# Two graph-attention layers on eight cores: query group 0 guarded in two parts of 16 key tiles

### What is the reference?

```python
def gat0(x, E, adj, W, a):                    # layer 0
    s, d = (x @ W) @ a[:64, 0], (E @ W) @ a[64:, 0]
    e = s[:, None] + d[None, :]
    e = where(e > 0, e, 0.2 * e)
    e = where(adj > 0, e, -9e15)
    return elu(softmax(e, axis=1) @ E + x)
x = layernorm(x + gat0(x, entities, adj, W0, a0))
x = layernorm(x + gat1(x, adj, W1, a1))       # layer 1: keys, values and queries from x; h' = softmax @ (x W1^T)
```

### Which lines change?

Query group 0 is treated as two parts, each with its own guard. Part -1 (`EARLY`) has key tiles 0 to 15, part 0 has tiles 16 to 31, and each has its own row u, its own accumulator and its own denominators. The early sums are copied out, and when part 0 is done both are added, the early ones multiplied by exp(u_0 - u_early). On GpSimd the sum over entities waits for VectorE's `z0_made`, and the load of group 2's edges follows that sum. VectorE makes 2 instead of 5 scores ahead of the first guard. The guard of group 1 moves to the end of group 0. All indices of guards shift by one (`nth(m)` is m + 2). The load of `nodes_T` for group 1 moves to the start.

```diff
-    TILES = (range(T), range(SPLIT), range(SPLIT, T))
+    EARLY, HEAD = -1, T // 2
+    AHEAD = 2
+    SUM_AT, ZERO_SUMS_AT, TURN_ZERO_AT, ZERO_U_AT = 0, 4, 8, 12
+    KEEP_NEXT_S_AT, KEEP_SUM_AT, KEEP_ZERO_AT, KEEP_ZERO_U_AT = 1, 3, 7, 14
+    EARLY_TURN_AT, EARLY_DEN_AT, NEXT_SUMS_AT = 20, 24, 28
...
         def guard_of(k):
             n, jt = divmod(k, T)
+            if n == 0 and jt < HEAD:
+                return EARLY
             return n if n < G or jt < SPLIT else LAST
+        def tiles_of(m):
+            if m <= 0:
+                return range(HEAD) if m == EARLY else range(HEAD, T)
+            return range(T) if m < FIRST else range(SPLIT) if m == FIRST else range(SPLIT, T)
...
             load_nodes_T(0)
             sp.dma_start(x[:, 0:GT, :], nodes[:, 0:GT, :]).then_inc(first_nodes_in, 16)
+            load_nodes_T(1)
             sp.wait_ge(chunk_in[0][CHUNKS - 1], 16)
             sp.dma_start(x[:, GT:NEAR * GT, :], nodes[:, GT:NEAR * GT, :]).then_inc(nodes_in, 16)
-            load_nodes_T(1)
...
+            def weigh_early():
+                here, rows = halves[:, 0:GT, :], early_room()
+                pool.wait_ge(attended_made, nth(EARLY))
+                pool.wait_ge(sum_kept, 1)
+                mine(pool.tensor_tensor(here, rows[:, :, 0:F], rows[:, :, F:], ALU.add))
+                pool.wait_ge(early_weight_made, 1)
+                mine(pool.tensor_tensor(here, here, wide(early_weight[:, :]), ALU.mult))
...
             pool.wait_ge(values_in, 16)
+            pool.wait_ge(z0_made, 1)
             add_values()
             load(2)
+            weigh_early()
...
+            def early_difference():
+                dve.wait_ge(dve_step, steps[0])
+                dve.tensor_tensor(early_weight[:, :], early_u[:, 1, :], early_u[:, 0, :], ALU.subtract
+                                  ).then_inc(early_weighed, 1)
...
-            make_turners()
             dve.wait_ge(primed, 1)
-            for k in range(BANKS):
+            for k in range(AHEAD):
                 score_step(k)
             dve.wait_ge(dve_step, steps[0])
-            for _ in guard(0):
+            for _ in guard(EARLY):
                 pass
...
+                if n == 0 and ZERO_GUARD_AT <= jt < EARLY_WEIGHT_AT:
+                    for _ in range(3):
+                        next(zero_guard, None)
+                if n == 1 and jt == NEXT_GUARD_AT:
+                    for _ in guard(1):
+                        pass
...
+            def beside_first(jt):
+                if jt == SUM_AT:
+                    sum_over_partitions()
+                if jt == ZERO_SUMS_AT:
+                    guard_sums(0)
+                if jt == TURN_ZERO_AT:
+                    turn_sums(guard_copy(0))
+                if jt == ZERO_U_AT:
+                    spread_u(0)
+                if jt == EARLY_TURN_AT:
+                    turn(EARLY)
+                if jt == EARLY_DEN_AT:
+                    turn_sums(den_copy(EARLY))
+                if jt == NEXT_SUMS_AT:
+                    for chunk in range(CHUNKS - 1):
+                        guard_sums(1, chunk=chunk)
+            def close_first():
+                guard_sums(1, chunk=CHUNKS - 1)
+                use(T - 4)
+                use(T - 3)
+                turn_sums(guard_copy(1))
+                use(T - 2)
+                use(T - 1)
+                count_quad(T - 2 * QUADS)
+                count_quad(T - QUADS)
+                turn(0)
+                spread_u(1)
...
-            for chunk in range(CHUNKS):
-                if chunk == CHUNKS - 1:
-                    keep_going(7)
-                guard_sums(0, chunk=chunk)
-            keep_going(4)
-            turn_sums(guard_copy(0))
-            keep_going(8)
-            spread_u(0)
+            keep_going(1)
+            guard_sums(EARLY)
+            keep_going(2)
+            turn_sums(guard_copy(EARLY))
+            keep_going(6)
+            spread_u(EARLY)
+            spread_s(1)
...
+                if k == T - 2 * QUADS:
+                    close_first()
```

More of the change, by code:

```diff
@@ L139, in two_attention_layers @@
         found = sb("found", [P, GT, WINDOWS], F32)
+        found_early = sb("found_early", [P, GT, WINDOWS], F32)
+        early_u = sb("early_u", [P, 2, GT], F32)
+        early_weight = sb("early_weight", [P, GT], F32)
+        early_den = sb("early_den", [P, GT], F32)
         logs = sb("logs", [P, GT, WINDOWS], F32)
@@ L297, in guard_bank, with s_bank @@
         def guard_bank(m):
-            return acc[m % 2] if m - 1 in LATE or m == LAST else sums
-        def row_bank(m):
-            return acc[1] if m == 0 else acc[m % 2]
+            return acc[m % 2] if m == 0 or m - 1 in LATE or m == LAST else sums
+        def s_bank(n):
+            return acc[(1, 0)[n]] if n < 2 else acc[n % 2]
         def guard_copy(m):
-            return m if m < 2 else 3 if m == 2 else m + 1 if m < FIRST else 10 if m == FIRST else 12
+            return (0, 1, 3, 5)[m + 1] if m < 3 else m + 3 if m < FIRST else 12 if m == FIRST else 14
         def den_copy(m):
-            return 2 if m == 0 else m + 3 if m < G - 1 else (11, 13, 14)[m - G + 1]
+            return (2, 4)[m + 1] if m <= 0 else m + 5 if m < G - 1 else (13, 15, 16)[m - G + 1]
         def sums_out(c):
-            return score[0] if c == 14 else acc[(0, 1, 0, 0, 1, 0, 1, 0, 1, 0, 0, 1, 1, 0)[c]]
+            return score[0] if c == 16 else acc[(0, 0, 1, 1, 0, 0, 1, 0, 1, 0, 1, 0, 0, 1, 1, 0)[c]]
         def rows_of(g):
@@ L456, in attend @@
                 steps[0] += 1
+                if g == 0:
+                    pool.wait_ge(pool_step, steps[0])
+                    mine(pool.tensor_tensor(tmp_b[:, :, :], tmp_b[:, :, :], halves[:, 0:GT, :],
+                                            ALU.add))
                 pool.wait_ge(den_made, g + 1)
@@ L651, in keep_sums @@
                 if guard is not None:
-                    act.wait_ge(guard_done, guard + 1)
+                    act.wait_ge(guard_done, nth(guard))
                     rows, at = guard_bank(guard), guard_copy(guard)
@@ L712, in keep_sum, with weigh_early @@
                 act.wait_ge(sum_done, 1)
-                nc.scalar.copy(value_sum[:, 0, :], acc[1][:, P:P + F]).then_inc(sum_kept, 1)
+                nc.scalar.copy(value_sum[:, 0, :], acc[0][:, P:P + F]).then_inc(sum_kept, 1)
+            def weigh_early():
+                act.wait_ge(early_weighed, 1)
+                nc.scalar.activation(early_weight[:, :], early_weight[:, :], ACT.Exp, scale=BIG
+                                     ).then_inc(early_weight_made, 1)
+            def beside_first(jt):
+                if jt == KEEP_NEXT_S_AT:
+                    keep_s(1)
+                if jt == KEEP_SUM_AT:
+                    keep_sum()
+                if jt == KEEP_ZERO_AT:
+                    keep_sums(guard=0)
+                if jt == KEEP_ZERO_U_AT:
+                    keep_u(0)
+                if jt == KEEP_EARLY_AT:
+                    keep_acc(EARLY)
+                if jt == KEEP_EARLY_DEN_AT:
+                    keep_sums(den=EARLY)
+                if jt == KEEP_EARLY_TURNED_AT:
+                    keep_attended(EARLY)
+                if jt == EARLY_EXP_AT:
+                    weigh_early()
             keep_s(0)
             make_weights0()
-            keep_sums(guard=0)
-            keep_u(0)
+            keep_sums(guard=EARLY)
+            keep_u(EARLY)
             for k in range(STEPS):
                 n, jt = divmod(k, T)
-                if n > 0 and jt == (TURN_AT if n < G else LAST_ACC_AT):
+                if n == 0:
+                    beside_first(jt)
+                if k == T:
+                    keep_sums(guard=1)
+                    keep_acc(0)
+                    keep_u(1)
+                if n > 1 and jt == (TURN_AT if n < G else LAST_ACC_AT):
                     keep_acc(n - 1)
@@ L728, in _ @@
                     keep_sums(guard=None if n in LATE else n + 1, den=n - 1)
-                if n in LATE and jt == (KEEP_SUMS_AT if n > 0 else KEEP_SECOND_AT):
+                if n > 0 and n in LATE and jt == KEEP_SUMS_AT:
                     keep_sums(guard=n + 1)
-                if n == 0 and jt == SUM_AT + QUADS:
-                    keep_sum()
                 if n >= 2 and jt == (WEIGHTS_AT if n < G else LAST_WEIGHTS_AT - 1):
@@ L757, in _ @@
                         keep_sum_T()
-                if (n < NEAR - 1 or n == G - 1) and jt == due(KEEP_S_AT, n):
+                if (n == NEAR - 2 or n == G - 1) and jt == due(KEEP_S_AT, n):
                     keep_s(n + 1)
@@ L761, in _ @@
                     keep_far_rows()
-                if n < G and jt == due(KEEP_U_AT, n):
+                if 0 < n < G and jt == due(KEEP_U_AT, n):
                     keep_u(n + 1)
@@ L864, in guard @@
             def guard(m):
-                layer, tiles = m // G, queries_at(min(m, G))
+                layer, tiles = max(m, 0) // G, queries_at(max(min(m, G), 0))
```

(97 more changed lines are left out.)

88 lines of the change are left out of this document (49 added, 39 removed).

### What does the profiler show before the change?

One profiled execution on the slowest core, in us unless ns is written; L12 is line 12 of the kernel. 1 busy time (PEld: TensorE's weight loads), 2 busy tenths in 40 slices (PEclk: granted clock), 3 DMA queues, 4 the chain that ended last, 5 costly groups with the idle time before them and its releaser, 6 DMA issues.

```text
span 347.3 us, 5674 instructions; the slowest of 8 cores (342.7 to 347.3 us)
## 1 busy us (share of the span) xinstructions
PE 309.8 (89%) x1948; PEld 91.0 (26%) x1948; DVE 279.1 (80%) x562; ACT 220.8 (64%) x435; POOL 141.0 (41%) x202
## 2 busy tenths in 40 slices
PE   3254779989999999999999999999999999999990
PEld 2011322322222222222222222223222222422340
DVE  2682268479988899989989998998999989889725
ACT  0020067638777678877867877786798777676730
POOL 8870000031133831864492286429227831724001
PEclk9999969989999999999999999999999999999997
DMA  8999999999999997699499789940000000000000
GB/s 174 182 166 165 183 188 172 175 189 172 176 169 170 166 175 131 120 177 166 93 164 173 147 123 169 161 96 2 1 3 0 0 2 0 2 2 0 2 0 15
DMA packets 6490, 37.95 MB, mean 109 GB/s; under 512 B 746, under 2 KB 1150, under 8 KB 2238
## 3 DMA queue, kind: packets, MB, share of 16 engines
q0 software_dynamic: 4608, 33.56, 57.0%
q1 hardware_dynamic: 1854, 4.04, 5.4%
HBM read 71.01 MB, written 0.14 MB: 205 GB/s over the span
## 4 chain that ended last, share of the span: by engine, by line
PE 59%; DVE 12%; issue 10%; DMA 10%; ACT 4%; POOL 4%; POOLq 0%; ACTq 0%; DVEq 0%
PE acc L1367 27%; PE sums L1380 13%; DMA edges<-in_adj_dram 10%; DVE score L951 9%; PE score L1346 8%; PE sums L1313 3%; ACT probs L601 2%; PE acc L1337 2%; POOL values L466 2%; PE acc L1313 1%; PE acc L1323 1%; PE acc L1401 1%; DVE logs L877 1%; POOL edges L394 1%; PE acc L1453 0%
## 5 line engine op out<-in xcount | busy, mean ns | idle before, releaser
L951 DVE SCALAR_TENSOR_TENSOR score<-s_row,nd_col,edges 128x512 f32<-128x512 f32 x288 | 225.0, 821 | 25.2 <-ACT probs L601 22.6
L601 ACT ACTIVATE probs<-score,d_col 128x512 f32<-128x512 f32 x288 | 182.6, 689 | 61.7 <-PE score L1346 61.7
L1367 PE MATMUL acc<-probs,values 128*64 128x512 f32 x576 | 142.1, 612 | 0.0
L1380 PE MATMUL sums<-probs,den_ones 128*9 128x512 f32 x576 | 71.0, 606 | 0.0
L1346 PE MATMUL score<-u_rows,ones_b 32*128 32x512 bf16 x288 | 51.1, 389 | 6.8 <-DVE score L951 5.2
L1367 PEld LDWEIGHTS acc<-probs,values 128*64 128x64 f32 x576 | 35.4, 137 | 59.4 <-issue 47.6
L394 POOL DMA_DIRECT2D edges<-in_adj_dram x32 | 18.0, 574 | 71.8 <-DVE score L951 71.0
L1346 PEld LDWEIGHTS score<-u_rows,ones_b 32*128 32x128 bf16 x288 | 12.9, 91 | 82.8 <-DVE score L951 59.2
L1313 PE MATMUL sums<-edges,guard_weights 128*8 128x512 bf16 x192 | 14.3, 419 | 8.0 <-DMA edges<-in_adj_dram 7.4
L660 ACT COPY sums_sb<-sums 128x512 f32<-128x512 f32 x11 | 6.5, 591 | 23.0 <-PE sums L1313 20.1
L1380 PEld LDWEIGHTS sums<-probs,den_ones 128*9 128x9 f32 x576 | 12.0, 90 | 29.8 <-issue 29.7
(11 more groups left out here) (211 smaller groups left out, 272.3 us busy)
## 6 DMA issues: line engine op xcount, KB each, us to landing
edges<-in_adj_dram POOLq DMA_DIRECT2D x32, 1024.0 KB, 27.5
s_row<-far_rows_dram SPq DMA_DIRECT2D x5, 256.0 KB, 5.9
values<-in_entities_dram SPq DMA_DIRECT2D x1, 1024.0 KB, 7.8
x<-in_nodes_dram SPq DMA_DIRECT2D x1, 640.0 KB, 18.1
nodes_T_sb<-in_nodes_T_dram SPq DMA_DIRECT2D x3, 128.0 KB, 12.2
x<-in_nodes_dram SPq DMA_DIRECT2D x1, 256.0 KB, 11.1
x<-in_nodes_dram SPq DMA_DIRECT2D x1, 128.0 KB, 18.9
out_dram<-values SPq DMA_DIRECT2D x1, 128.0 KB, 1.7
```

The costliest lines, as they stand in the source:

```text
L601: nc.scalar.activation(probs[:, k % PROBS, :], score[k % BANKS][:, :], ACT.Exp, bias=d_col[:, layer_of(n), jt:jt + 1], scale=BIG).then_inc ...
L951: dve.scalar_tensor_tensor(out=score[k % BANKS][:, :], in0=s_row[:, n % 2, :], scalar=nd8_col[:, layer_of(n), jt:jt + 1], in1=edges[:, edg ...
L1367: ins = pe.matmul(acc[m % 2][h:h + HALF, :], values[layer_of(n)][:, jt, :], probs[:, k % PROBS, :], start=k < first_step(m) + 2, stop=k >= ...
L1380: last = pe.matmul(sums[q * QUAD:q * QUAD + WINDOWS + 1, :], den_ones[:, :], probs[:, (b * QUADS + q) % PROBS, :], start=b * QUADS == firs ...
```

### What were the times without the change?

| | before |
|---|---|
| median of 3 runs | 348.79 us (346.94 to 348.92) |
| profiled execution, span of the slowest core (core 1) | 347.3 us |
| spans of the 8 cores | 342.7 to 347.3 us |
| TensorE matmul / VectorE / ScalarE / GpSimd busy | 89% / 80% / 64% / 41% |
| chain that ended last: TensorE / VectorE / DMA / issue | 59% / 12% / 10% / 10% |
| DMA engines' busy share until 120 us | 0.92 to 1.04 |

### What was predicted before the run?

The prediction took TensorE to set the end, with group 2's edges, landing at 90.2 us, limiting the gain: 348.8 - 5.1 + 1.7 + 0.7 = 346.1 us, or 344.4 if the clock holds; it took 345.7 us, range 342.8 to 348.6.

### Faster or slower?

New time over old: 0.995, so faster.

The changed kernel takes 346.67 us (median of 20 runs), the kernel before 348.39 us beside it: a ratio of 0.995, with a 95% interval of 0.9936 to 0.9964. It is 1.7 us faster. The profiled execution has its slowest core, core 5, at 343.9 us, and the cores lie at 341.4 to 343.9 us.

What follows compares the result with a forecast made beforehand.

Steps and rivals of the forecast that it cites:

- half the key tiles let the fills start near 32 us: Group 0's start: with 16 key tiles under their own guard, the chunk used at 23.1 us suffices; fills start 12 us earlier.
- TensorE sets the end: Whole kernel: TensorE, 89% busy, was taken as the engine that fixes the end.
- transfers which did not move would pass on only part of it: At group 2's sums: edges don't come earlier, so of the 12 us only 5.1 us can pass.
- the gate at group 2's edges: Step 16 of group 1: last chunk lands at 90.2 us; TensorE arrives at 86 to 89 us, stands 1 to 4.
- The gain of 5.1 us at this gate: Group 2's sums: from 95.3 us in the kernel before to the edges' landing at 90.2 us, 5.1 us gained.
- The 1.7 us for a low clock: TensorE after standing for group 2's edges: sixteen count matmuls take 3.59 instead of 1.91 us, 1.7 us lost.
- 0.7 us for the restart: Restarting the score chain after TensorE's stand for group 2's edges: about 0.7 us lost.
- The work added on TensorE: Transposes of early sums and of their denominators, one more guard turn and one more row spread: together about 2.5 us.
- The sum of 346.1 us: Whole kernel: 348.8 - 5.1 + 1.7 + 0.7 = 346.1 us; 344.4 if the clock holds.
- within 1%: Case of a time within 1% of the kernel before: chance 0.50, against 0.42 faster and 0.08 slower.
- The strongest way to the other side: Group 0's two extra guard chains stall TensorE and drop the clock; group 2's sums only near 100 us, about 353 us.

### Why the prediction came near in time and named the wrong transfer

The main cause: the first fill came 12.2 us earlier, but the end moved 2.0 us (mean of the eight cores), because a load that was not moved, the node rows of groups 3 to 7, still arrived at about 80 us. VectorE stood 1.9 to 3.4 us for it at step 10 of group 1 on every core, and the end followed 262.6 to 262.7 us after its arrival on each of them. With VectorE's work on these rows six steps later and nothing else changed, VectorE waited for them on no core, TensorE began group 2's sums at 88.9 us in the mean instead of 90.8, and the kernel took 344.69 us, 0.9906 of the kernel before, against 0.995 for the change as it is (measured apart). So this load held the end, but the sums came only 1.9 us earlier without it; of the 12.2 us some 8.3 us were lost elsewhere, ahead of these sums.

One time does not fit and stays open: with half of group 2's edges not loaded the kernel took 0.9915 of the kernel before, though VectorE still waited for the rows and group 2's sums began at 90.8 us as before that edit. 0.3 us of it lie behind these sums; the edit also let group 3's edges come 13 us earlier.

Step by step:

- That half the key tiles let the fills start near 32 us, 12 us earlier, was right: 30.1 us in the mean, 12.2 us earlier. That TensorE sets the end was right only in part: at the point that fixed it the chain ran through VectorE and a DMA.
- That transfers which did not move would pass on only part of it was right. The step that failed is the name of the transfer. The prediction put the gate at group 2's edges, at 90.2 us, and had TensorE reach them at 86 to 89 us and stand there 1 to 4 us. TensorE reached them at 89.4 to 91.9 us, about 0.8 to 1.7 us after they had landed, and stood nowhere. They were the next limit, just behind: without one of their four chunks the ratio was 0.9941, against 0.9961 for the changed kernel beside it, intervals overlapping. With the work on the rows later TensorE stood 0.48 us for them on one core, and on two cores 0.6 and 1.0 us for the last chunk of group 3's edges, at 115 us: a third limit that the prediction did not name.
- The gain of 5.1 us at this gate was sized on core 1, the slowest core of that execution, where the kernel before began group 2's sums at 95.3 us. In the mean they began at 92.8 us, 2.9 us after the edges landed. The gate that held left 2.0 us: 1.5 us for which the rows had lain unread in the kernel before, 0.4 us by which they landed earlier, and 0.1 us behind them.
- The 1.7 us for a low clock and 0.7 us for the restart were put behind the gate, as losses that the kernel before did not have. They occurred ahead of it: at the start of group 1 eight `use` matmuls took 3.28 us where 1.94 us is usual, and the fills waited for VectorE one by one. The clock loss was no new one either: in the kernel before sixteen `count` matmuls took 3.0 to 3.6 us instead of 1.91 us near 72 us on four of the eight cores, and the mean granted clock of the eight cores is 0.972 before and 0.969 after. Bringing group 1's guard forward made its first `use` 2.2 us earlier and gained nothing (0.9984): VectorE stood longer for the rows, 4.9 instead of 3.0 us on core 1, and on six cores the clock fell again behind them. So in the execution of the change that was profiled with the result these terms cost nothing at the end; in a second one a clock loss behind the rows cost 0.8 us on two of the eight cores.
- The work added on TensorE was read well, 2.5 us against 0.66 + 0.40 + 0.66 + 0.66 = 2.4 us in the trace, but stands in no term of the sum. It lies ahead of the gate, between the first `use` and group 1.
- The sum of 346.1 us and the forecast of 345.7 us lie 0.6 and 1.0 us from the measured 346.67 us, the range held it, and within 1% was the likeliest case. That is partly luck: a gain that was too large met losses that belonged elsewhere.
- The strongest way to the other side, stalls of the two extra guard chains up to 100 us, did not come: TensorE was at group 2's sums by 91.9 us. But most of the 12.2 us was lost in stalls all the same. By the first `use` 3.6 us were gone (on core 5 TensorE stood 2.78 us for group 0's last chunk there); by the first `use` of group 1 another 3.0 us; by group 2's sums another 3.6 us. Of the last at most 2.1 us belong to the node rows and group 2's edges: with the work on the rows later and half of these edges not loaded the sums began at 88.6 us instead of 90.8 us.

What the prediction could have seen: in the kernel before the rows were issued at 62.55 us on core 1 and landed 18.1 us later, at 80.7 us, and VectorE began on them at 84.6 us there and at 79.9 us on the fastest core. Over the eight cores the rows lay unread for 0.0 to 4.0 us, 1.5 us in the mean, and group 2's edges for 1.3 to 5.1 us, 2.9 us in the mean; on every core the rows had less. A larger gain had to meet this load first, ahead of group 2's edges.

The 640 KB took 18.9 us beside other traffic; no run loaded them alone, so what they would take without it is not shown. From 60 to 80 us the DMA engines were busy all the time (share 1.00 to 1.04, 164 to 191 GB/s). From 61.8 to 81.3 us on core 5 SyncE's queue, with the rows and the 128 KB issued just ahead of them, moved 0.79 MB in 224 packets, and GpSimd's queue, with the edges, 2.72 MB in 370: 23% of the bytes for SyncE's queue, with mean packets of 3.5 and 7.3 KB. With half of group 2's edges not loaded the rows took 17.6 to 18.6 us, as group 3's edges followed at once and the engines stayed busy (0.98 to 1.06). The Trainium skill, "DMA: Bandwidth & Descriptors", section "Queues, rings and completion order", says that a DMA engine takes turns between its queues packet by packet. If the packets of the profile are meant, that rule would give SyncE's queue 3.5 / 10.8, 32% of 181 GB/s, and its 0.79 MB some 13.6 us, an estimate. The trace does not agree in size: the two loads were through after 19.4 us.

### What carries over to other kernels?

When the start of a kernel is moved, list every load that does not move with it, with its landing and the step that first reads it on any engine. The gain ends at the one with the least slack, even if it is small and belongs to another engine than the one that sets the time. Look at all cores, but do not take an equal distance for a cause: from VectorE's work on the node rows to group 2's sums it was 10.6 us on all eight cores of the changed kernel, and 10.6 to 10.9 us in the kernel before, where VectorE did not wait. The wait itself on every core, and the run that moved the reader, name the cause. A load that is left out as a test brings the loads queued behind it forward: with half of group 2's edges not loaded, group 3's were in 13 us earlier. And an edit that gains nothing may only be hidden: the earlier guard of group 1 was worth nothing alone, and about 2.2 us from the first `use` to group 2's sums once the transfers were out of the way.

### What did the runs show of the hardware?

TensorE's granted clock fell while the engine was still at work between short stands. From the windows of core 5 of the changed kernel (time, length, busy us of each engine, granted clock, DMA share, GB/s):

```profile
30.00:35.00 5.00, 2.12 (x16) 0.51 (x13) 4.41 (x10) 4.27 (x8) 0.00 (x0) 0.68 1.00 157
35.00:40.00 5.00, 3.48 (x16) 0.97 (x18) 1.30 (x3) 1.75 (x3) 0.00 (x0) 0.50 1.05 182
...
70.00:75.00 5.00, 2.96 (x30) 1.08 (x22) 1.61 (x7) 2.47 (x5) 0.00 (x0) 1.00 1.00 185
75.00:80.00 5.00, 4.44 (x11) 1.00 (x11) 3.21 (x5) 4.11 (x8) 1.22 (x2) 0.66 1.00 174
```

From 30 to 35 us TensorE was busy for 2.12 of 5 us, and through all of 35 to 40 us, with the end of the stand of 2.78 us and the first `use` matmuls in it, it had the lower of its two levels, 1.2 instead of 2.4 GHz. From 70 to 75 us it was busy for 2.96 of 5 us, with no stand over 1.36 us, and in the next 5 us the clock was at 0.66 in the mean.
